# First cross layer of the first chunk, tile by tile in fp32 beside the attention

## The chip, the cores and the metric

One NeuronCore of one Trainium2 chip runs the whole kernel. The metric is the device time of one execution in microseconds. The kernel before takes 2108.87 us (median of 3 runs, 2108.66 to 2109.92). Engines by their short names: PE (TensorE, matrix multiplication), DVE (VectorE), ACT (ScalarE), POOL (GpSimd, here only issuing gathers), SP (SyncE, issuing weight loads).

## The reference

A ranking model over 2048 items, in float32. Each item has a target embedding (128), and a history of 50 rows gathered from a table of 91,718. What is computed:

```
target  = item_id_feat + gelu(ln(item_emb @ mm_w + mm_b))
x       = concat(t, seq, t - seq, t * seq)            # 50 history rows
scores  = relu(x @ aw1 + ab1) @ aw2 + ab2; masked; weights = softmax(scores)
hist    = sum(weights * seq)
sparse  = [like, view, item_id, item_img, hist]       # 5 fields of 128
se      = sparse * sigmoid(relu(mean(sparse) @ se_w1 + se_b1) @ se_w2 + se_b2)
dnn_in  = concat(se, (se_i @ bil_W_i) * se_j for i < j)  # 15 features of 128 = 1920
xc      = dnn_in
for i in 0, 1:
    xc  = dnn_in * (xc @ cross_K[i] + cross_bias[i]) + xc   # 1920 x 1920 matrices
h       = gelu(ln(xc @ w1 + b1)); h = gelu(ln(h @ w2 + b2))
out     = sigmoid(h @ w3 + b3)
```

## The kernel before

The 2048 items are 16 tiles of 128; four tiles make a chunk (`TILES`, line 22). Features lie on partitions, items along the free axis, so one matmul of a chunk has 512 columns. Each engine walks its own program of steps, written by `make_plan` (line 102): a `Step` says which product step runs and which pieces of the attention of later tiles lie beside it.

*Opening.* The attention of tiles 0 to 3 runs alone, one group of ten history rows a step (`opening_step`). For a group g in step s: PE transposes the ten gathered rows (`transposes`, `transposes2`), ACT copies them to SBUF (`copy_eT`), DVE multiplies by the target (`times_target`, L1116). In step s+1 PE computes the hidden layer (`hidden`, L528 and L532), DVE its maximum with the negative bias (`hidden_max`, L1130), and PE the scores (`score`, L539). In step s+2 DVE takes the running softmax maximum (`softmax_max`, L1138 to L1144), ACT the exponentials and ten weighings (`exps`, `weigh`, L821 to L829), DVE the sum over the ten rows (`history`, L1164 and L1167). After the last group come the tail pieces: `tail_fold` (L1172 to L1182), `tail_gate` and `tail_gate_apply` (L834, L1188 to L1190), the transposes of the five fields, the bilinear products (`tail_bilinear`, L567) and the pairs (`tail_pairs`, L1199). The next tile's head pieces are `head_aim` (L1093 to L1103), `head_turn`, `head_share` and `head_neg`. Each tile of chunk 0 is then split into a high and a low part, X0h and X0l (`tail_hi`, `tail_lo`), in fp32r.

*Chunks.* For each chunk, 30 product steps: 15 output column blocks n of the first layer, then 15 of the second. A step is three units of five 128x128 blocks (`KG` = 5, `UNITS` = 3), and each block is multiplied three times (`products`, L586 to L588: high by high, high by low, low by high). Each unit of the matrix, 320 KB, is streamed by SP into a ring of six (`raw`, `WRING`), split by ACT (`w_hi`, L870) and DVE (`w_lo`, L1225), and released by `w_free`. Two PSUM banks alternate (`BANKS`); DVE scales a finished block (`x_scale`, L1253) in the next step, which frees its bank, and splits the result for the next layer with ACT (`x_hi` L895, `x_lo` L1271). Between the units of a step stand the attention pieces of the next chunk's tiles: the groups of its four tiles start at steps 1, 7, 13 and 19 (`GROUP_STEPS`, line 81), and there one tile's ten rows are transposed at once (L503). In `step`, DVE's order is: softmax maximum, weight split, scale, hidden maximum, history, second split and `x_lo`, pairs, target product, third split, gate, fold, aim. ACT's is: exponentials, weighings, `x_hi`, copy of the transposed rows. Then follows the w1 stage of the chunk (`w1_products`, L638 to L640), in which the next chunk's features are reloaded from DRAM (`rows_load`), where ACT stored them (`tail_store`).

POOL gathers one row set of 128 items at a time: 50 for a tile's history into `e`, and 3 for its fields into `S`. `e` holds one tile; a group's place is gathered again once its `history` is done (`e_free`).

Of the kernel before, what the change touches and what calls it, by code (L numbers as in the profile page):

```python
# [12 lines left out]
P = 128  # L13
# [17 lines left out]
LAST = TILES[0] - 1  # L31
AHEAD = TILES[0] + 1
# [35 lines left out]
for _name, _n in (("g1", 4), ("lb1", 4), ("g2", 2), ("lb2", 2), ("w3", 2 * TPC * TPC), ("cb", 2 * FEATS), ("ab1t", 1), ("aw2h", 2)):  # L68
# [19 lines left out]
class Step:  # L88


    def __init__(self, chunk, k):
        self.chunk, self.k = chunk, k
        self.layer, self.n = (None, None) if chunk is None else divmod(k, FEATS)
        self.grp = self.open = self.summed = None
        self.fetch = self.aim = self.swing = self.share = self.neg = None
        self.fold = self.gate = self.lift = self.pair = None
        self.fc = TILES[chunk - 1] if chunk else 0

        self.sums = []


def make_plan():
    lead = 3
    open_steps = lead + sum(len(groups(t)) for t in range(TILES[0])) + 4
# [4 lines left out]
    for j in range(TILES[0]):  # L109
        where.append([lead + NG * j + g for g in range(len(groups(j)))])  # L110
    for c in range(1, CHUNKS):
        at = open_steps + STEPS * (c - 1)
        where += [[at + k for k in ks] for ks in GROUP_STEPS[TILES[c]]]
    for t, ks in enumerate(where):
        for g, k in enumerate(ks):
            plan[k].grp = plan[k + 1].open = plan[k + 2].summed = (t, g)

            plan[k + 3 if (t, g) == (LAST, len(ks) - 2) else k + 2].sums.append((t, g))
        s, last = ks[0], ks[-1]
        if t < TILES[0]:  # L120
# [6 lines left out]
        gate = last + 2 if t < TILES[0] else last + 3  # L127
# [3 lines left out]
    return plan[:open_steps], [plan[open_steps + STEPS * c:open_steps + STEPS * (c + 1)] for c in range(CHUNKS)]  # L131

# [12 lines left out]
def build(nc, idx_d, table_d, cate_d, embT_d, rows_d, cols_d, mmw_d, aw1_d, bil_d, kx_d, w1_d, w2_d, out_d, ntiles):  # L145
    assert sum(TILES) == ntiles
    with ExitStack() as ctx:
# [37 lines left out]
        X0h = sb("X0h", [P, TPC, FEATS, P], F32R)  # L185
        X1h = sb("X1h", [P, TPC, FEATS, P], F32R)
# [107 lines left out]
        raw_landed = [sem(f"raw_landed{i}") for i in range(WRING)]  # L294
        w_free = sem("w_free")
# [15 lines left out]
        dn_free = sem("dn_free")  # L311
# [44 lines left out]
        opening, chunks = make_plan()  # L356
        TOTAL = CHUNKS * STREAM
# [5 lines left out]
        def width(w):  # L363
            return KG * P if w % STREAM < BLOCKS else H1
# [43 lines left out]
        def _(sp):  # L408
# [11 lines left out]
            def source(w):  # L420
                b = w % STREAM
# [15 lines left out]
        def _(pool):  # L437
# [20 lines left out]
            for t in range(ntiles):  # L458
                for g, (first, n) in enumerate(groups(t)):
                    if g == 2 and t + 1 < ntiles and t != LAST:  # L460
                        if t == 0:
                            pool.wait_ge(idx_in, DMA)
# [14 lines left out]
                if t == LAST:  # L477
                    features(t + 1)
# [3 lines left out]
        def _(pe):  # L482
# [80 lines left out]
            def tail_bilinear():  # L563
                pe.wait_ge(seT_ready, 1).then_inc(seT_ready, -1)
                pe.wait_ge(bank4_free, 1).then_inc(bank4_free, -1)
                for i in range(4):
                    last = mm(mps[:, i * P:(i + 1) * P], bil[:, i, :], dn[:, i, :], start=True, stop=True)  # L567
# [3 lines left out]
            def products(c, layer, n, kg):  # L571
# [6 lines left out]
                w = c * STREAM + (layer * FEATS + n) * UNITS + kg  # L578
                low = raw_slot(w)
                pe.wait_ge(w_ready, 1).then_inc(w_ready, -1)  # L580
                for i in range(KG):
# [7 lines left out]
                    if i == 0:  # L589
# [3 lines left out]
                        if w:  # L593
                            m2.then_inc(w_free, 1)
# [23 lines left out]
            def w1_products(c):  # L618
# [5 lines left out]
                for k, b in [(k, b) for k in range(whole) for b in tiles]:  # L624
# [9 lines left out]
                    w = c * STREAM + BLOCKS + k  # L634
# [54 lines left out]
            def opening_step(p):  # L689
# [6 lines left out]
                if p.pair is not None:  # L696
                    tail_bilinear()
# [10 lines left out]
            def step(p):  # L708
                T, k = p.fc, p.k
                products(p.chunk, p.layer, p.n, 0)  # L710
# [4 lines left out]
                if p.pair is not None:  # L715
                    tail_bilinear()
# [3 lines left out]
                products(p.chunk, p.layer, p.n, 1)  # L720
# [9 lines left out]
                products(p.chunk, p.layer, p.n, 2)  # L730
# [12 lines left out]
            for p in opening:  # L743
                if p.lift == 0:
                    pe.wait_ge(late_in, 2 * DMA)
                opening_step(p)
            for c in range(CHUNKS):
# [19 lines left out]
        def _(act):  # L767
# [68 lines left out]
            def tail_copy(t, opened=False):  # L836
                if 0 < t <= TILES[0]:
                    act.wait_ge(dn_free, 1).then_inc(dn_free, -1)
                elif t:
                    act.wait_ge(dnn_stored, DMA * (t - TILES[0]))  # L840
                if opened:
                    act.wait_ge(tp2_ready, 1).then_inc(tp2_ready, -1)
                    done(af(dn[:, 0:FIELDS, :].rearrange("p s b -> p (s b)"), tps2, ACT.Copy))
                    act.sem_inc(tp2_free, 1)
                else:
                    act.wait_ge(tp_ready, 1).then_inc(tp_ready, -1)
                    done(af(dn[:, 0:FIELDS, :].rearrange("p s b -> p (s b)"), tps, ACT.Copy))
# [8 lines left out]
            def tail_hi(j):  # L856
                act.wait_ge(dn_full, 1).then_inc(dn_full, -1)
                a = FIELDS if j == LAST else 0
                af(X0h[:, j, a:FEATS, :], dn[:, a:FEATS, :], ACT.Copy).then_inc(hi_done, 1)

            def tail_hi_fields(j):
                af(X0h[:, j, 0:FIELDS, :], dn[:, 0:FIELDS, :], ACT.Copy).then_inc(hi_done, 1)


            def w_hi(w):
                rs, n = raw_slot(w), width(w)
                act.wait_ge(raw_landed[rs], DMA).then_inc(raw_landed[rs], -DMA)
                if w >= LOOK:
# [74 lines left out]
            def unit(c, b):  # L943

                if c * STREAM + b + LOOK < ENDING:
                    w_hi(c * STREAM + b + LOOK)

            def opening_step(p):
                if p.fetch is not None:
                    head_fetch(p.fetch)  # L950
                if p.lift is not None:
                    tail_copy(p.lift, opened=True)
                    if p.lift == LAST:
                        tail_hi_fields(p.lift)
# [11 lines left out]
                if p.pair is not None:  # L966
                    tail_hi(p.pair)

            def step(p):
# [10 lines left out]
                unit(c, 3 * k)  # L980
# [5 lines left out]
                if p.n or p.layer:  # L986
                    x_hi(*((c, p.layer, p.n - 1) if p.n else (c, 0, FEATS - 1)))
# [4 lines left out]
                unit(c, 3 * k + 1)  # L992
# [9 lines left out]
                unit(c, 3 * k + 2)  # L1002
                if p.pair is not None:
# [24 lines left out]
            for p in opening:  # L1028
                opening_step(p)
                if p.k == 6:  # L1030
                    for w in range(LOOK):
                        w_hi(w)
# [27 lines left out]
        def _(dve):  # L1060
# [133 lines left out]
            def tail_pairs():  # L1194
                dve.wait_ge(m_ready, 1).then_inc(m_ready, -1)
                at = FIELDS
                for i in range(4):
                    n = FIELDS - 1 - i
                    v.tensor_tensor(dn[:, at:at + n, :], dn[:, i + 1:FIELDS, :],  # L1199
# [5 lines left out]
                dve.sem_inc(dn_full, 1)  # L1205

            def tail_lo(j):
                a = FIELDS if j == LAST else 0
                dve.wait_ge(hi_done, 1).then_inc(hi_done, -1)
                hi = X0h[:, j, a:FEATS, :].bitcast(F32)  # L1210
                done(v.tensor_tensor(X0l[:, j, a:FEATS, :], dn[:, a:FEATS, :], hi, ALU.subtract))
                if j == LAST:
                    dve.sem_inc(x_ready, FEATS - FIELDS)
                dve.sem_inc(dn_free, 1)

            def tail_lo_fields(j):
                dve.wait_ge(hi_done, 1).then_inc(hi_done, -1)
                hi = X0h[:, j, 0:FIELDS, :].bitcast(F32)
                v.tensor_tensor(X0l[:, j, 0:FIELDS, :], dn[:, 0:FIELDS, :], hi, ALU.subtract).then_inc(x_ready, FIELDS)

# [23 lines left out]

            def x_sum(c, layer, n):
                T = TILES[c]
                v.tensor_tensor(fresh(c, layer, n), X0h[:, 0:T, n, :].bitcast(F32), X0l[:, 0:T, n, :].bitcast(F32),
                                ALU.add).then_inc(sum_done, 1)

            def x_scale(c, layer, n):  # L1250
                dve.wait_ge(sum_done, 1).then_inc(sum_done, -1)
# [21 lines left out]
            def unit(c, b):  # L1273
                if c * STREAM + b + LOOK < ENDING:
                    w_lo(c * STREAM + b + LOOK)

            def unit_out(c, b):
                if c * STREAM + b + LOOK < ENDING:
# [47 lines left out]
            def opening_step(p):  # L1326
# [8 lines left out]
                if p.pair is not None:  # L1335
                    if p.pair == LAST:
                        tail_lo_fields(p.pair)
                    tail_pairs()
# [8 lines left out]
                if p.pair is not None:  # L1347
                    tail_lo(p.pair)

            def step(p):  # L1350
                c, k, T = p.chunk, p.k, p.fc
                prev = (c, p.layer, p.n - 1) if p.n else (c, 0, FEATS - 1) if p.layer else None
# [3 lines left out]
                if prev:  # L1356
                    x_sum(*prev)
# [4 lines left out]
                unit(c, 3 * k)  # L1362
                if prev:
                    x_scale(*prev)
                unit_out(c, 3 * k)
# [4 lines left out]
                if prev:  # L1370
                    x_end(*prev)
# [10 lines left out]
                unit(c, 3 * k + 1)  # L1382
                if prev:
                    x_lo(*prev)
                unit_out(c, 3 * k + 1)
                if p.pair is not None:
                    tail_pairs()
# [3 lines left out]
                unit(c, 3 * k + 2)  # L1391
                unit_out(c, 3 * k + 2)
# [61 lines left out]
            for p in opening:  # L1454
                opening_step(p)
                if p.k == 6:
                    for w in range(LOOK):
                        w_lo(w)
                        w_out()
# [92 lines left out]
```

## Time and profile before

| | us |
|---|---|
| median of 3 runs | 2108.87 |
| the profiled execution | 2104.58 |
| its span, first to last instruction | 2102.6 |
| opening, to the first product of chunk 0 | 324.7 |
| chunk 0, first layer | 324.7 to 536.7 |
| chunk 0, second layer | 536.7 to 737.2 |
| rest (w1 stage of chunk 0, chunks 1 to 3, end) | 737.2 to 2102.6 |

| engine | busy us | share |
|---|---|---|
| PE | 1933.7 | 92% |
| DVE | 1336.6 | 64% |
| ACT | 903.2 | 43% |
| POOL | 894.0 | 43% |

The mean granted clock of TensorE over the span is 0.940 of full speed. A busy share is an average over the span; the stages differ, so the rows below are read stage by stage. An fp32 matmul stands in the trace as two records, an fp32r one and a transpose as one.

### The profile page before, as it was taken

Reading aid. Unit: us, or ns where it says so; the run is one execution under the profiler, and the core shown is the slowest. Engines: PE = TensorE matmul, PEld = TensorE weight load, DVE = VectorE, ACT = ScalarE, POOL = GpSimd, SP = SyncE. Lnnn points to the kernel's source line nnn. Section 1 sums busy time; section 2 is a strip of 40 time slices with the busy share of each in tenths; the row PEclk is TensorE's granted clock in tenths of the full one; section 3 lists DMA queues with packets and bytes.
Section 4 is the critical chain, followed back from the end, with each engine's and each line's share of the span. In section 5 each row is a group of like instructions: output and inputs, shape, how many; then the busy total and the mean of one; then the engine's idle time right before and its main releaser. Section 6 shows DMA issues by size and latency. Waiting matters only on the chain. (4 is left out here: it accounts for less than half of the span.)

```text
span 2102.6 us, 32483 instructions
## 1 busy us (share of the span) xinstructions
PE 1933.7 (92%) x9608; PEld 1519.9 (72%) x9608; DVE 1336.6 (64%) x2248; ACT 903.2 (43%) x1927; POOL 894.0 (43%) x854
## 2 busy tenths in 40 slices
PE   1665658999999999999999999999999999999997
PEld 1444436777777887777777887777777888888886
DVE  4464555667778756667778755667778654445553
ACT  1443443544445334664444235654445243322234
POOL 7777776555555621565655512556551000000000
PEclk6676558999999999999999999999999999999998
DMA  5112123334334452334434452334433353333320
GB/s 166 51 50 52 50 52 101 96 108 132 116 107 123 143 193 72 93 99 126 123 106 125 141 187 68 96 101 127 119 110 94 117 167 126 94 95 98 97 68 1
DMA packets 99676, 220.29 MB, mean 105 GB/s; under 512 B 21792, under 2 KB 27184, under 8 KB 99376
## 3 DMA queue, kind: packets, MB, share of 16 engines
q1 hardware_dynamic: 63072, 136.90, 21.4%
q0 software_dynamic: 27136, 55.63, 10.3%
q10 hardware_dynamic: 9296, 25.70, 3.3%
q8 instruction: 80, 1.31, 0.3%
q14 instruction: 92, 0.75, 0.1%
HBM read 205.29 MB, written 12.85 MB: 104 GB/s over the span
## 5 line engine op out<-in xcount | busy, mean ns | idle before, releaser
L445 POOL DMA_INDIRECT e<-in_item_table,idx_all x800 | 839.5, 1049 | 648.3 <-issue 301.0
L870 ACT ACTIVATE Wh<-raw 128x640 fp32r<-128x640 f32 (+1 forms) x411 | 293.8, 723 | 509.7 <-ACTq L869 508.0
L1225 DVE TENSOR_TENSOR Wl<-raw,Wh 128x640 fp32r<-128x640 f32 (+1 forms) x411 | 331.9, 807 | 279.1 <-DVEq L1224 277.7
L586 PE MATMUL psum<-X0h,Wh 128*128 128x512 f32 x900 | 361.4, 402 | 1.2 <-PEq L584 1.2
L586 PE MATMUL psum<-X1h,Wh 128*128 128x512 f32 x900 | 357.1, 397 | 0.0
L587 PE MATMUL psum<-X0l,Wh 128*128 128x512 f32 x900 | 351.4, 390 | 0.0
L588 PE MATMUL psum<-X0h,Wl 128*128 128x512 f32 x900 | 351.1, 390 | 0.0
L587 PE MATMUL psum<-X1l,Wh 128*128 128x512 f32 x900 | 350.9, 390 | 0.0
L588 PE MATMUL psum<-X1h,Wl 128*128 128x512 f32 x900 | 350.4, 389 | 0.0
L829 ACT ACTIVATE e<-e,pw 128x128 f32<-128x128 f32 x800 | 242.8, 388 | 15.3 <-ACTq L142 15.3
L586 PEld LDWEIGHTS psum<-X0h,Wh 128*128 128x128 f32 x900 | 169.4, 188 | 36.5 <-issue 3.3
L588 PEld LDWEIGHTS psum<-X0h,Wl 128*128 128x128 f32 x900 | 169.1, 188 | 36.8
L588 PEld LDWEIGHTS psum<-X1h,Wl 128*128 128x128 f32 x900 | 169.0, 188 | 36.1
L586 PEld LDWEIGHTS psum<-X1h,Wh 128*128 128x128 f32 x900 | 169.1, 188 | 34.5 <-issue 1.0
L587 PEld LDWEIGHTS psum<-X1l,Wh 128*128 128x128 f32 x900 | 169.2, 188 | 32.9
L587 PEld LDWEIGHTS psum<-X0l,Wh 128*128 128x128 f32 x900 | 169.6, 188 | 32.0
L1164 DVE TENSOR_REDUCE hist<-e 128x128 f32<-128x1280 f32 (+1 forms) x65 | 156.5, 2407 | 52.5 <-DVEq L1162 49.9
L528 PE MATMUL psum<-eT,A 128*64 128x512 f32 (+2 forms) x640 | 139.1, 516 | 18.9 <-PEq L522 18.5
L1116 DVE TENSOR_TENSOR teT<-eT,tT 128x1280 f32<-128x1280 f32 x79 | 117.4, 1487 | 41.2 <-DVEq L1114 41.2
L539 PEld LDWEIGHTS psum<-cols,hidT 128*128 128x128 f32 x800 | 113.5, 215 | 40.4 <-issue 36.6
L539 PE MATMUL psum<-cols,hidT 128*128 128x2 f32 x800 | 108.8, 261 | 33.8 <-PEq L537 33.6
L532 PE MATMUL psum<-teT,A 128*64 128x512 f32 (+2 forms) x640 | 134.3, 500 | 0.0
(159 smaller groups left out, 2169.8 us busy)
## 6 DMA issues: line engine op xcount, KB each, us to landing
raw<-in_cross_K SPq DMA_DIRECT2D x360, 320.0 KB, 2.9
raw<-in_w SPq DMA_DIRECT2D x51, 256.0 KB, 3.0
e<-in_item_table,idx_all POOLq DMA_INDIRECT x800, 2.5
dnn_scratch<-dn ACTq DMA_DIRECT2D x12, 960.0 KB, 4.4
x1f<-dnn_scratch ACTq DMA_DIRECT2D x3, 2048.0 KB, 9.8
x1f<-dnn_scratch ACTq DMA_DIRECT2D x3, 1792.0 KB, 17.0
e<-in_w SPq DMA_DIRECT2D x9, 256.0 KB, 4.7
dn<-in_embT SPq DMA_DIRECT2D x1, 1024.0 KB, 5.3
```

The lines of the kernel that those rows point to most:

```text
L445: nc.gpsimd.indirect_dma_start(out=dst, out_offset=None, in_=table, in_offset=bass.IndirectOffsetOnAxis(ap=idx_all[:, t, s:s + 1], axis=0) ...
L528: last = mm(hsum[u * HID:(u + 1) * HID, a:b], A12[:], eT[:, u, a:b], start=True, stop=False)
L532: last = mm(hsum[u * HID:(u + 1) * HID, a:b], A3[:], teT[:, u, a:b], start=False, stop=True)
L539: last = mm(to[:, 2 * s:2 * s + 2], hidT[:, s * P:(s + 1) * P], col("aw2h", 0, 2), start=True, stop=True)
L586: m0 = mm(out, wh, Xh[:, 0:T, k, :], start=(k == 0), stop=False)
L587: m1 = mm(out, wh, Xl[:, 0:T, k, :], start=False, stop=False)
L588: m2 = mm(out, wl, Xh[:, 0:T, k, :], start=False, stop=(k == FEATS - 1))
L829: last = af(x, x, ACT.Copy, scale=pw[:, g % 2, s:s + 1])
L870: af(Wh[:, split_slot(w), 0:n], raw[:, rs, 0:n], ACT.Copy).then_inc(hi_done, 1)
L1116: v.tensor_tensor(teT[:].rearrange("p u (s b) -> p (u s) b", b=P), eT[:].rearrange("p u (s b) -> p (u s) b", b=P), tT[:, par:par + 1, :].t ...
L1164: done(v.tensor_reduce(hist[:] if g else acc[:, par, :], x, AX.X, ALU.add))
L1225: v.tensor_tensor(Wl[:, rs, 0:n], raw[:, rs, 0:n], Wh[:, slot, 0:n].bitcast(F32), ALU.subtract).then_inc(lo_done, 1)
```

## The change

The opening now holds tile 0 alone. Three passes of 15 steps follow (`early`): pass a computes the first cross layer of tile a, in plain fp32 with one matmul of 128 columns a block, beside the attention of tile a+1, whose five groups stand in steps 0 to 4. Tile 3's first layer is computed in the same form in chunk 0's first 15 steps, and the groups of tiles 4 to 7 stand at steps 1, 8, 14 and 20 of chunk 0. Column blocks 0 to 7 of the first matrix are loaded once into `kept` (24 units), which later becomes X1h and X0h; blocks 8 to 14 are streamed through the ring in each of the four passes. The weights of these passes are not split. The results are written to x1f in fp32 and split for the second layer in chunk 0's steps 5 to 15 (`HALVES`). In chunk 0 the sums X0h + X0l fall away, since x0f holds the features. Tiles 0 to 7 are gathered without the waits after every five rows. The shortened last groups (`TAPER`) are now those of tile 0.

```diff
-LAST = TILES[0] - 1
-AHEAD = TILES[0] + 1
+OPEN = 1
+LAST = OPEN - 1
+AHEAD = TILES[0] + TILES[1]
...
+PASSES = TILES[0] - 1
+KEPT = 8
+LOOSE = (FEATS - KEPT) * UNITS
+SHIFT = PASSES * LOOSE - KEPT * UNITS
+WHOLE = SHIFT + FEATS * UNITS
+HALVES = {5: (0, 1), 6: (2, 3), 7: (4, 5), 8: (6, 7)}
+HALVES.update({k: (k - 1,) for k in range(9, FEATS)})
...
+    0: [[s + g for g in range(NG)] for s in (1, 8, 14, 20)],
...
+    early_steps = open_steps + PASSES * FEATS
     plan = [Step(None, k) for k in range(open_steps)]
+    plan += [Step(0, k, a) for a in range(PASSES) for k in range(FEATS)]
...
+    where += [[open_steps + FEATS * a + g for g in range(NG)] for a in range(PASSES)]
...
+            for b in range(KEPT * UNITS):
+                if b > 1:
+                    sp.wait_ge(kept_landed[b % 2], b // 2 * DMA)
+                n, kg = divmod(b, UNITS)
+                sp.dma_start(kept[:, n, kg * KG:(kg + 1) * KG, :].rearrange("p f b -> p (f b)"), kx_d[b]).then_inc(kept_landed[b % 2], DMA)
...
+            def solo_products(a, n, kg):
+                out = xps[:, bank(a, n), 0:P]
+                if kg == 0:
+                    pe.wait_ge(bank_free, 1).then_inc(bank_free, -1)
+                if n < KEPT:
+                    def block(i):
+                        return kept[:, n, kg * KG + i, :]
+                else:
+                    w = a * LOOSE + (n - KEPT) * UNITS + kg
+                    rs = raw_slot(w)
+                    pe.wait_ge(raw_landed[rs], DMA).then_inc(raw_landed[rs], -DMA)
+
+                    def block(i):
+                        return raw[:, rs, i * P:(i + 1) * P]
+                for i in range(KG):
+                    k = kg * KG + i
+                    if n == 0:
+                        pe.wait_ge(x_ready, 1).then_inc(x_ready, -1)
+                    last = mm(out, block(i), x0f[:, a, k, :], start=(k == 0), stop=(k == FEATS - 1))
+                    if i == 0 and n >= KEPT and w:
+                        last.then_inc(w_free, 1)
+                if kg == UNITS - 1:
+                    last.then_inc(mm_done, 1)
...
+            def solo_scale(a, n):
+                dve.wait_ge(mm_done, 1).then_inc(mm_done, -1)
+                v.scalar_tensor_tensor(out=x1f[:, a, n, :], in0=xps[:, bank(a, n), 0:P], scalar=col("cb", n), in1=x0f[:, a, n, :],
+                                       op0=ALU.add, op1=ALU.mult).then_inc(scaled, 1)
+
+            def solo_end(a, n):
+                dve.wait_ge(scaled, 1).then_inc(scaled, -1)
+                dve.sem_inc(bank_free, 1)
+                if a == PASSES and n >= TPC - 1:
+                    dve.sem_inc(xnew_ready, TPC if n == TPC - 1 else 1)
...
                 if p.summed:
                     softmax_max(*p.summed)
                 if T and k == 0:
                     h1_rest(c - 1)
-                unit(c, 3 * k)
-                if prev:
-                    x_scale(*prev)
-                unit_out(c, 3 * k)
+                if not p.early:
+                    unit(c, 3 * k)
+                if p.last:
+                    solo_scale(*p.last)
+                elif p.prev:
+                    x_scale(*p.prev)
+                if not p.early:
+                    unit_out(c, 3 * k)
...
```

## Rows read from the trace of the kernel before

**Rows 1.** Windows by stage: window, length; busy us (instructions) by engine; clock, DMA share, GB/s.

```profile
44.30:126.00 81.70, 51.95 (x257) 33.12 (x258) 42.59 (x80) 31.55 (x85) 63.25 (x61) 0.69 0.19 51
126.00:324.70 198.70, 117.97 (x537) 81.15 (x536) 111.56 (x208) 82.66 (x236) 152.81 (x151) 0.63 0.20 51
324.70:536.70 212.00, 210.77 (x1111) 165.12 (x1110) 139.38 (x227) 94.47 (x206) 122.49 (x118) 1.00 0.39 111
536.70:737.20 200.50, 199.86 (x1036) 158.30 (x1036) 153.12 (x252) 88.00 (x202) 116.96 (x111) 1.00 0.42 124
```

**Rows 2.** The page's groups, the gathers: count, busy us, mean ns, idle before.

```profile
L445 POOL DMA_INDIRECT e<-in_item_table,idx_all x800 | 839.5, 1049 | 648.3 <-issue 301.0
```

**Rows 3.** Timeline of DVE, start of the opening: start us, us, engine, line, operation.

```profile
61.05 0.22 DVE L1138 SCALAR_TENSOR_TENSOR sc<-psum,tiny,keep 128x10 f32<-128x10 f32 x1
...
77.44 0.29 DVE L1093 TENSOR_TENSOR tgt<-S 128x128 f32<-128x128 f32 x1 [0.31 <-DVEq L142]
...
80.77 0.23 DVE L1138 SCALAR_TENSOR_TENSOR sc<-psum,tiny,keep 128x10 f32<-128x10 f32 x1 [0.26 <-DVEq L1137]
...
102.91 0.23 DVE L1138 SCALAR_TENSOR_TENSOR sc<-psum,tiny,keep 128x10 f32<-128x10 f32 x1 [0.35 <-DVEq L1137]
...
112.03 0.23 DVE L1138 SCALAR_TENSOR_TENSOR sc<-psum,tiny,keep 128x10 f32<-128x10 f32 x1 [0.26 <-DVEq L1137]
```

**Rows 4.** Timeline of DVE, end of the opening, tile 3's last groups and tail.

```profile
297.78 0.23 DVE L1138 SCALAR_TENSOR_TENSOR sc<-psum,tiny,keep 128x10 f32<-128x10 f32 x1 [0.26 <-DVEq L1137]
...
306.30 0.22 DVE L1138 SCALAR_TENSOR_TENSOR sc<-psum,tiny,keep 128x6 f32<-128x6 f32 x1 [0.26 <-DVEq L1137]
...
309.24 0.22 DVE L1138 SCALAR_TENSOR_TENSOR sc<-psum,tiny,keep 128x4 f32<-128x4 f32 x1 [1.28 <-DVEq L1137]
...
315.79 0.28 DVE L1172 TENSOR_SCALAR S<-acc,tiny 128x128 f32<-128x128 f32 x1
...
318.44 0.17 DVE L1188 TENSOR_SCALAR tiny<-tiny 128x5 f32<-128x5 f32 x1 [0.62 <-DVEq L1187]
...
325.23 1.68 DVE L1199 TENSOR_TENSOR dn<-dn,psum 128x512 f32<-128x512 f32 x4 [0.71 <-DVEq L1195]
```

**Rows 5.** Timeline of PE at full clock: hidden, transposes, scores, bilinear products.

```profile
438.39 1.08 PE L528 MATMUL psum<-eT,A 128*64 128x512 f32 x4
...
440.70 1.31 PE L503 MATMUL psum<-ident,e 128*128 128x128 f32 x10
...
448.71 1.17 PE L539 MATMUL psum<-cols,hidT 128*128 128x2 f32 x10
...
719.24 1.05 PE L567 MATMUL psum<-dn,bil 128*128 128x128 f32 x8
720.05 0.48 PE L586 MATMUL psum<-X1h,Wh 128*128 128x512 f32 x1
```

**Rows 6.** Timeline of PE after a long idle: the same bilinear products.

```profile
323.04 2.04 PE L567 MATMUL psum<-dn,bil 128*128 128x128 f32 x8 [1.37 <-PEq L565]
```

**Rows 7.** Timeline of DVE and ACT in chunk 0's steps with attention.

```profile
445.61 0.69 DVE L1271 TENSOR_TENSOR X1l<-x1f,X1h 128x512 fp32r<-128x512 f32 x1
...
479.65 1.49 DVE L1116 TENSOR_TENSOR teT<-eT,tT 128x1280 f32<-128x1280 f32 x1 [0.44 <-DVEq L1114]
481.06 0.82 DVE L1225 TENSOR_TENSOR Wl<-raw,Wh 128x640 fp32r<-128x640 f32 x1
...
482.73 0.23 DVE L1138 SCALAR_TENSOR_TENSOR sc<-psum,tiny,keep 128x10 f32<-128x10 f32 x1
...
484.92 3.03 ACT L829 ACTIVATE e<-e,pw 128x128 f32<-128x128 f32 x10 [0.19 <-ACTq L142]
...
491.14 0.35 DVE L1167 SCALAR_TENSOR_TENSOR acc<-acc,corr,hist 128x128 f32<-128x128 f32 x1 [0.24 <-DVEq L142]
```

**Rows 8.** The page's DMA issues, and the DMA rate from 730 to 780 us.

```profile
raw<-in_cross_K SPq DMA_DIRECT2D x360, 320.0 KB, 2.9
...
GB/s 386 403 192 200 64 202 0 97 211 30 193 408 428 406 388 376 404 403 397 406 381 363 203 249 25 218 5 162 48 98 164 41 221 31 231 0 227 35 180 82
```

More of the change, by code:

```diff
@@ L103, in make_plan @@
     lead = 3
-    open_steps = lead + sum(len(groups(t)) for t in range(TILES[0])) + 4
+    open_steps = lead + sum(len(groups(t)) for t in range(OPEN)) + 4
+    early_steps = open_steps + PASSES * FEATS
     plan = [Step(None, k) for k in range(open_steps)]
+    plan += [Step(0, k, a) for a in range(PASSES) for k in range(FEATS)]
     for c in range(CHUNKS):
@@ L119, in make_plan @@
         s, last = ks[0], ks[-1]
[L120 removed]
+        if t < OPEN:
             fetch, aim, swing = max(s - 5, 0), s - 3, s - 2
@@ L294, in build @@
         raw_landed = [sem(f"raw_landed{i}") for i in range(WRING)]
+        kept_landed = [sem(f"kept_landed{i}") for i in range(2)]
         w_free = sem("w_free")
@@ L355, in build @@
         NCONST = 4
-        opening, chunks = make_plan()
-        TOTAL = CHUNKS * STREAM
+        opening, early, chunks = make_plan()
+        TOTAL = SHIFT + CHUNKS * STREAM
         def finals(k):
@@ L477, in _ @@
                 if t == LAST:
+                    pool.wait_ge(idx_in, DMA)
                     features(t + 1)
@@ L709, in step @@
                 T, k = p.fc, p.k
-                products(p.chunk, p.layer, p.n, 0)
+                products(p, 0)
                 if T and 2 <= k < T + 2:
@@ L715, in step @@
                 if p.pair is not None:
-                    tail_bilinear()
+                    tail_bilinear(p.pair)
                 if p.grp:
                     transposes10(*p.grp)
-                products(p.chunk, p.layer, p.n, 1)
+                products(p, 1)
                 if p.swing is not None:
@@ L728, in step @@
                     fc_w3(T)
-                products(p.chunk, p.layer, p.n, 2)
+                products(p, 2)
                 if T and 2 <= k < T + 2:
@@ L746, in _ @@
                 opening_step(p)
+            for i in range(2):
+                pe.wait_ge(kept_landed[i], KEPT * UNITS // 2 * DMA)
+            for p in early:
+                step(p)
             for c in range(CHUNKS):
@@ L985, in step @@
                     weigh(*p.summed)
-                if p.n or p.layer:
-                    x_hi(*((c, p.layer, p.n - 1) if p.n else (c, 0, FEATS - 1)))
+                for n in p.split:
+                    x_hi(c, p.prev[1] if p.prev else 0, n)
                 if p.grp:
@@ L1001, in step @@
                     fc_gelu2(pairs(T)[1])
-                unit(c, 3 * k + 2)
-                if p.pair is not None:
+                if not p.early:
+                    unit(c, 3 * k + 2)
+                if p.pair is not None and p.pair >= TILES[0]:
                     tail_store(p.pair)
@@ L1029, in _ @@
                 opening_step(p)
-                if p.k == 6:
-                    for w in range(LOOK):
-                        w_hi(w)
+            for p in early:
+                step(p)
             for c in range(CHUNKS):
@@ L1204, in tail_pairs @@
                 dve.sem_inc(bank4_free, 1)
[L1205 to L1219, printed above, removed]
+                if t < TILES[0]:
+                    dve.sem_inc(x_ready, FEATS)
+                else:
+                    dve.sem_inc(dn_full, 1)
             def w_lo(w):
@@ L1455, in _ @@
                 opening_step(p)
[L1456 to L1459, printed above, removed]
+            for p in early:
+                step(p)
             for c in range(CHUNKS):
```

145 lines of the change are left out of this document (81 added, 64 removed).

## The prediction

> **What bounds the kernel now.** The stage windows come first [rows 1]. The opening (to 324.7 us) is four tiles of attention with no cross layer: PE is busy 51.95 of 81.7 us and then 117.97 of 198.7 us, at a mean granted clock of 0.69 and 0.63. From 324.7 us PE is busy 210.77 of 212.0 us in the first layer and 199.86 of 200.5 us in the second, clock 1.00. So from 324.7 us on PE is the bound, and only work taken from behind that point into the opening's idle PE can gain. The opening is paced by the gathers: 53 a tile (50 rows, 3 features), 1049 ns each [rows 2]; its last three tiles took 198.7 us, 66.2 each, or 1.25 us from gather to gather. What a step costs when its rows have landed is seen at the opening's start and end, in the distances of the softmax maxima (L1138): 102.91 to 112.03, 297.78 to 306.30 [rows 3, 4].
>
> **The change, part by part.** I call 0 of a pass its first fp32 product, S its softmax maximum.
>
> *Fp32 products.* 225 products of 128 columns a tile replace, for chunk 0's first layer, 675 of 512 columns over four tiles. Before has this form in the bilinear products: 4 products are 8 records, 719.24 to the next matmul at 720.05, or 0.101 us a record; the 8 have length 1.05 us, the score's 10 have 1.17 [rows 5]. I take 0.107: 15 products, one step, are 3.2 us. Bounds are 0.101 (3.0 us) and 0.131, 1.05/8 (3.9 us). The row shows two records a product. The Trainium skill (FP8 and Floating Point Precision, TensorE Precision Notes) says true fp32 takes four passes through the array. If these were four records of 0.107 us, a step would be 6.4 us and the change some 130 us slower. The trace disagrees on the count of records, and I leave the rule at a chance of 0.02.
>
> *New opening.* One tile, in 13 steps; its last groups are now the short ones. Its first maximum stays at 61.05. The second comes 3.3 us sooner than 80.77, since the next tile's aim (L1093 at 77.44 and what follows) is moved to step 9: 77.4 [rows 3]. Two distances of 9.1 and one of 8.5 lead to 104.1, then 2.9 and 2 of the moved aim to 109.0. From the last maximum to the end of the pairs it was 325.23 + 1.68 - 309.24 = 17.7 us [rows 4], less the fields' split, 17.3: first product at 126.3. The first three weight splits, at step 6, are gone, and tile 1's gathers run on meanwhile (last landed near 140, needed near 160), so the gathers bound no pass.
>
> *One pass* (tile a's layer beside tile a+1's attention, groups in steps 0 to 4). PE's own work in a full step is 3.2 + hidden 2.3 (438.39 to 440.70) + transposes 1.0 + score 1.05 = 7.6 us [rows 5]. But DVE and ACT walk in a ring. DVE does the maximum, waits for ACT's exponentials and ten weighings (484.92 + 3.03 - 482.73 = 5.2 us), reduces (2.5), folds in (0.6 with its links), and in a step with a group multiplies by the target (L1116, 479.65 to 481.06 = 1.4); only then comes the next maximum [rows 7]. Here L1167 ends 8.8 us after L1138; the hidden maximum, late in that step, will be early, so I take 8.6 us without and 10.0 with a group. Before, 10.2 us of products a step hid this ring, the products now hide only 3.2. Steps 0 and 1 are paced by PE: first maximum at 12.2. Then 10.0 x 3 + 8.6 (steps 2 to 5) = 50.8, step 6 8.6 and the tail's fold 2.1 (315.79 to 318.09, the ACT exponent before 318.44 [rows 4]): 61.5. Two PSUM banks let PE be one product step ahead of DVE: step 8 waits for step 6's scale, behind this fold, to 62.0, after 6 us of idle. Steps 8 to 14 are then 7 x 3.21, a turn 0.5, bilinear 0.9 and its wait 0.1, next target and share 0.7: 86.7. After an idle of this kind the clock is at its lower level: 8 bilinear records take 2.04 in place of 1.05 us [rows 6]; I add 1.6. A pass is 88.3 us, three are 264.9, and chunk 0 begins at 391.2. That is 66.5 us later than now.
>
> *Chunk 0's first layer* (tile 3 alone, groups of tile 4 in steps 1 to 5, of tile 5 in 8 to 12, tile 6 from 14). First maximum (step 3) at 16.0. Ten ring steps follow: five of tile 4, which add the aim 3.2 once, six low splits of 0.65 (L1271 in rows 7) and the fold 2.1, put step 8 at 72.4; its target product comes at 76.2, and PE's hidden, transposes and score bring tile 5's first maximum to 83.6 (0.5 for the clock). Step 10 has pairs 1.7 and aim 3.2: 15.6; steps 11 and 12 are 10.7 with one split, 13 is 9.3: 129.9. Layer 1's first product waits for that step's scale, to 131.7. Its first hidden waits for tile 6's target product in DVE's step 14, 6.2 us more. The layer took 212.0 us [rows 1], so this gives back 212.0 - 131.7 - 6.2 = 74.1 us.
>
> *Chunk 0's second layer.* Products as before; one group more lies in it (nine in place of eight), 4.4 us [rows 5]: 204.9 for 200.5. The sums X0h + X0l go, hidden beside PE. Later chunks are alike.
>
> *Transfers.* 24 kept blocks load in the opening, two in flight at 2.9 us to landing [rows 8]: 24 x 2.9 / 2 = 35 us, before 45, beside the images; I take 1 us there (0 to 4). In a pass 21 loose blocks of 320 KB go in seven steps: 6.9 MB in 23 us, six of them ahead, so 4.9 MB are 215 GB/s beside the gathers' 51. The DMA reached 386 to 428 GB/s in later stretches [rows 8]: hidden, at most 3 us a pass. Tile 7's store is now in the layer's last step, and chunk 1's reload waits for it: 1 us (0 to 3). Gathers in tens for tiles 5 to 7 are nothing: POOL has slack.
>
> **Sum.** 66.5 - 74.1 + 4.4 + 1 + 1 = -1.2 us. The profiled execution lies 2.0 us above its span (2104.58 against 2102.6); it goes to 2103.4. The median shown is 2108.87, 4.3 above that execution: 2107.7 us. There are 25 ring steps (five in each pass, ten in chunk 0), so 0.2 us in one of them is 5 us in the sum.
>
> **The rivals.**
> A, the ring is shorter, PE paces more. With PE's own 7.6 and 6.4 us in place of 10.0 and 8.6, 25 steps give 25 x 2.3 = 57 us back. For it: ACT starts soon after the maximum. Against: each term is a row, and DVE's order is fixed. At half, -29: 2079 us.
> B, slower: the granted clock stays low in the passes. In the opening PE, busy 59 to 64%, had 0.63 to 0.69. PE at 1.2 GHz needs about 14 us in a full step in place of the ring's 10 (products 6.4, hidden 3.9, score 2.2, transposes 1.3), and 3.2 us more in each of nine others. Whole: 3 x (3 x 4 + 9 x 3.2) = 122 us; at a third, 2149 us; it decides the sign from a twentieth (6 us) on. Against: PE is busy 72 of 88 us, and whatever slows it closes its gaps.
> C, slower: the hand-overs in the tail of a pass (fold, gate, bank, bilinear) or the loose blocks are late, 4 to 6 us a pass, as the same tail of tile 3 took 16.0 us from its last maximum to its pairs, 309.24 to 325.23 [rows 4], for 11 us of work by my count of its operations: +15, 2123 us.
> D, cheaper records. The Trainium skill (TensorE: Matmul & The Clock Gate, Back-to-back issue gap) gives 81 ns for 128 columns sustained, 0.77 us a step less, 30 us in all, an estimate. As a mechanism from rows: at 0.101 us a step is 3.0, the some 40 steps paced by PE give 8 us, 2100 us. The score's records, two columns wide, are no shorter than 0.1 us, so the weight load sets it, and no run here shows 81 ns.
>
> **How the numbers follow.** Forecast 0.46, A 0.22, B 0.10, C 0.14, D 0.06, four passes 0.02. A measurement of this kernel tells about 0.2%, 4.2 us, from no change. The forecast's own range is 2093 to 2122: 0.4 us either way in 25 ring steps is 10, a record of 0.101 is -8, and a third of the way to 0.131 with the transfers' bounds some +12, not all at once; it falls 0.15 faster, 0.17 same, 0.14 slower. With A and half or more of D on the faster side, B, C and four passes on the slower: 0.41, 0.20, 0.39. The range 2081 to 2137 leaves half of A and most of B out.
>
> **What would show it.** The first fp32 product of 128 columns at 126; the passes' firsts 88 us apart; L1138's successor distances of 10.0 in a pass; a PE gap of 6 us at step 8; the first 512-column product of layer 1 near 523 and w1's first near 736 (737.2 before). Passes of 76 us would be A, a clock below 0.9 in them B, over 92 us at full clock C. The forecast is wrong if the w1 stage begins more than 10 us from 736.

## The result and the profile after

The changed kernel takes 2120.92 us (median of 5, 2119.06 to 2124.34), the kernel before beside it 2108.66 (median of 5). The ratio is 1.0064, 95% interval 1.0051 to 1.0078: slower by 0.64%. The forecast was 2107.7 us and no change. Stage windows of the kernel after, columns as in [rows 1]: end of the opening, the three passes, chunk 0's two layers, the rest.

```profile
44.00:129.60 85.60, 40.82 (x203) 26.66 (x204) 39.04 (x85) 28.68 (x84) 63.79 (x65) 0.64 0.36 105
129.60:222.70 93.10, 81.16 (x649) 73.73 (x650) 40.32 (x82) 24.90 (x72) 68.93 (x68) 0.94 0.37 111
222.70:314.90 92.20, 79.84 (x652) 72.17 (x650) 40.78 (x83) 24.91 (x72) 52.95 (x54) 0.96 0.38 117
314.90:407.10 92.20, 81.66 (x644) 72.78 (x644) 40.46 (x82) 24.62 (x71) 53.38 (x53) 0.93 0.37 112
407.10:544.20 137.10, 111.61 (x850) 92.03 (x848) 78.31 (x149) 55.45 (x153) 85.09 (x83) 0.91 0.35 102
544.20:755.50 211.30, 207.12 (x1069) 162.61 (x1070) 153.66 (x255) 94.16 (x213) 135.44 (x129) 0.98 0.42 120
755.50:2117.30 1361.80, 1343.46 (x6644) 1075.23 (x6642) 871.13 (x1416) 602.16 (x1194) 392.46 (x370) 0.99 0.37 110
```

The first layer of chunk 0 took 212.0 us before [rows 1] and takes 137.1 now, 74.9 less, but it begins 82.4 us later, at 407.1 in place of 324.7. The second layer with its first wait takes 211.5 in place of 200.5 us, so the w1 stage begins at 755.7 instead of 737.2. The part behind it is 3.8 us shorter, and the span grows by 14.7 us (2102.6 to 2117.3). The granted clock averages 0.94, 0.96 and 0.93 in the passes. The profiled execution took 2119.17 us.

The timeline of PE in the first pass shows how a step with attention and the hand-over to step 8 look (start us, us, line, count; "x30" are one step's 15 products).

```profile
167.64 2.40 PE L628 MATMUL psum<-x0f,kept 128*128 128x128 f32 x20
169.87 1.18 PE L577 MATMUL psum<-cols,hidT 128*128 128x2 f32 x10
170.91 1.36 PE L628 MATMUL psum<-x0f,kept 128*128 128x128 f32 x10
174.19 1.08 PE L566 MATMUL psum<-eT,A 128*64 128x512 f32 x4 [1.92 <-PEq L560]
...
178.83 1.18 PE L577 MATMUL psum<-cols,hidT 128*128 128x2 f32 x10
179.86 3.59 PE L628 MATMUL psum<-x0f,kept 128*128 128x128 f32 x30
...
194.49 5.88 PE L628 MATMUL psum<-x0f,raw 128*128 128x128 f32 x30 [6.48 <-PEq L620]
200.21 0.71 PE L598 MATMUL psum<-ident,S 128*128 128x128 f32 x5
```

In the full steps shown PE idles 1.92 us before the hidden layer: it waits for DVE's target product. Before step 8 it idles 6.48 us, and the 15 products behind that idle take 5.88 us where 3.59 is the full-clock time. What ends that idle is DVE's scale of product 6, behind the history and the fold; PE starts 0.45 us after its end. A late weight block is not the cause: between 180 and 197.5 us SP issues none, since its ring is full. Timeline of DVE:

```profile
193.69 0.35 DVE L1294 SCALAR_TENSOR_TENSOR x1f<-psum,cols,x0f 128x128 f32<-128x128 f32 x1 [0.70 <-DVEq L1293]
```

The softmax maxima (L1196 now, L1138 before) in the same pass, timeline of DVE:

```profile
153.97 0.22 DVE L1196 SCALAR_TENSOR_TENSOR sc<-psum,tiny,keep 128x10 f32<-128x10 f32 x1
...
163.96 0.22 DVE L1196 SCALAR_TENSOR_TENSOR sc<-psum,tiny,keep 128x10 f32<-128x10 f32 x1
...
173.96 0.22 DVE L1196 SCALAR_TENSOR_TENSOR sc<-psum,tiny,keep 128x10 f32<-128x10 f32 x1
...
182.54 0.23 DVE L1196 SCALAR_TENSOR_TENSOR sc<-psum,tiny,keep 128x10 f32<-128x10 f32 x1 [0.26 <-DVEq L1195]
```

They are 10.0 us apart with a group and 8.6 without, to the tenth what the prediction took from [rows 7]. Only the first distance of each pass is shorter, 9.3 us.

### The profile page after: what moved, and what is told of

It reads as the page before. It is cut to its first block and busy times, and to the rows that moved or that the text cites. A ratio compares the mean times of both kernels' runs of the same rounds, so it can differ in the third digit from the quotient of the medians.

```text
span 2117.3 us, 34645 instructions
## 1 busy us (share of the span) xinstructions
PE 1951.3 (92%) x10733; PEld 1580.7 (75%) x10733; DVE 1281.9 (61%) x2213; ACT 859.7 (41%) x1862; POOL 884.1 (42%) x854
## 3 DMA queue, kind: packets, MB, share of 16 engines
q0 software_dynamic: 27136, 55.63, 10.2%
## 5 line engine op out<-in xcount | busy, mean ns | idle before, releaser
L1272 DVE TENSOR_TENSOR Wl<-raw,Wh 128x640 fp32r<-128x640 f32 (+1 forms) x366 | 295.1, 806 | 259.7 <-DVEq L1271 257.8
L930 ACT ACTIVATE Wh<-raw 128x640 fp32r<-128x640 f32 (+1 forms) x366 | 261.1, 721 | 448.3 <-ACTq L929 447.0
L653 PE MATMUL psum<-X0h,Wh 128*128 128x512 f32 x675 | 270.4, 401 | 0.0
L654 PE MATMUL psum<-X0l,Wh 128*128 128x512 f32 x675 | 263.2, 390 | 0.0
L655 PE MATMUL psum<-X0h,Wl 128*128 128x512 f32 x675 | 263.2, 390 | 0.0
L1222 DVE TENSOR_REDUCE hist<-e 128x128 f32<-128x1280 f32 (+1 forms) x65 | 155.6, 2394 | 60.9 <-DVEq L1220 60.9
L655 PEld LDWEIGHTS psum<-X0h,Wl 128*128 128x128 f32 x675 | 126.7, 188 | 27.4
L653 PEld LDWEIGHTS psum<-X0h,Wh 128*128 128x128 f32 x675 | 126.8, 188 | 26.3 <-issue 1.4
L654 PEld LDWEIGHTS psum<-X0l,Wh 128*128 128x128 f32 x675 | 127.0, 188 | 24.1
L566 PEld LDWEIGHTS psum<-eT,A 128*64 128x64 f32 x640 | 43.2, 145 | 114.2 <-issue 113.3
L1188 DVE TENSOR_TENSOR hidT<-psum,negT 128x640 f32<-128x640 f32 (+1 forms) x81 | 66.1, 816 | 101.5 <-DVEq L1187 96.5
## 6 DMA issues: line engine op xcount, KB each, us to landing
x1f<-dnn_scratch ACTq DMA_DIRECT2D x3, 1792.0 KB, 14.7
```

The lines of the kernel that those rows point to most:

```text
L566: last = mm(hsum[u * HID:(u + 1) * HID, a:b], A12[:], eT[:, u, a:b], start=True, stop=False)
L653: m0 = mm(out, wh, Xh[:, 0:T, k, :], start=(k == 0), stop=False)
L654: m1 = mm(out, wh, Xl[:, 0:T, k, :], start=False, stop=False)
L655: m2 = mm(out, wl, Xh[:, 0:T, k, :], start=False, stop=(k == FEATS - 1))
L930: af(Wh[:, split_slot(w), 0:n], raw[:, rs, 0:n], ACT.Copy).then_inc(hi_done, 1)
L1188: v.tensor_tensor(hidT[:, 0:n * P].rearrange("p (s b) -> p s b", b=P), hsum[:, 0:n * P].rearrange("p (s b) -> p s b", b=P), negT[:, par:pa ...
```

## The experiments

Base of all is the kernel after. The length of a pass is compared by its first maximum: from one pass's to the next's (for the third, to tile 4's) it is 91.0, 92.1 and 96.0 us in the kernel after. The third distance holds one more product step than a pass. Theory R: a ring of DVE and ACT (10.0 us for a group) paces the steps with attention. F: DVE's hand-over of PSUM banks behind history and fold makes the idle before step 8. K: the kept loads delay the opening.

**Groups two steps apart.**

```diff
-    where += [[open_steps + FEATS * a + g for g in range(NG)] for a in range(PASSES)]
+    where += [[open_steps + FEATS * a + 2 * g for g in range(NG)] for a in range(PASSES)]
```

> The groups of the three passes stand in steps 0, 2, 4, 6, 8 instead of 0 to 4; nothing else. Theory R (the DVE and ACT ring of 10.0 us per group holds PE, and the fold holds step 8): two product steps and one group are 2 x 3.42 + 4.6 = 11.4 us of PE work, more than the ring, so PE paces the passes: softmax maxima 11.4 us apart, a pass 15 x 3.42 + 5 x 4.6 + 2.3 = 77 us instead of 93.8, no idle of 6 us before step 8, the whole 50 us shorter, some 2067 us in span and 2071 in time. Rival B (PE or its clock sets the passes whatever the order): a pass stays at 92 to 96, time within 10 us of 2120.9. Rival G (gathers): a pass not under 66.3 us, so it would not show here.

Measured 2173.86 us, ratio to before 1.0304 (1.0287 to 1.0321): 53 us slower than the change, the opposite of what I expected. The timeline of PE in its first pass:

```profile
153.39 1.97 PE L566 MATMUL psum<-eT,A 128*64 128x512 f32 x4 [3.92 <-PEq L560]
...
172.09 1.72 PE L566 MATMUL psum<-eT,A 128*64 128x512 f32 x4 [4.66 <-PEq L560]
...
189.92 1.97 PE L566 MATMUL psum<-eT,A 128*64 128x512 f32 x4 [4.66 <-PEq L560]
```

The hidden layers stand 18 to 19 us apart, with an idle of 3.9 and then 4.7 us before each. With groups in successive steps, PE makes group g's scores while DVE and ACT walk the ring of group g-1. Two steps apart, the target product of group g stands behind the history of g-1 in the same step, and g's hidden layer, scores and maximum all follow it. From the maximum at 161.92 us to the end of the target product at 171.94 it is 10.0 us, the ring, and from there to the next maximum at 179.75 another 7.8, PE's part: they are in series. Part of the latter is the lower clock, as the four hidden records take 1.72 to 1.97 us instead of 1.08. I had counted the work per step and not who waits for whom. Rival B's 92 to 96 us whatever the order falls, since the passes became some 111 us long; rival G was not tested by this. R is neither shown nor refuted by the time, but the new distance, 17.6 to 19.0 us between maxima in this pass, is ring plus PE's part.

**Four of ten weighings** (the other six are left out for tiles 1 to 3).

```diff
-                for s in range(2 * n):
+                for s in range(4 if 1 <= t <= PASSES else 2 * n):
```

> Left out: six of the ten weighings of each group of tiles 1 to 3 (4 are done), so ACT's part of the ring is 1.8 us shorter in the passes. Theory R: maxima in the passes 8.2 us apart instead of 10.0 in steps with a group (PE's own 8.0 to 8.5 then takes over) and 6.8 to 8 instead of 8.6 without; a pass 6 to 9 us shorter, in all 18 to 27 us less. Rival (ACT is not on the path, PE or DVE alone is): pass and time unchanged.

Measured 2101.6 us in one run, 19 less than the change. Timeline of DVE in a step with a group:

```profile
164.94 0.22 DVE L1196 SCALAR_TENSOR_TENSOR sc<-psum,tiny,keep 128x10 f32<-128x10 f32 x1
...
167.69 0.82 DVE L1188 TENSOR_TENSOR hidT<-psum,negT 128x640 f32<-128x640 f32 x1 [1.16 <-DVEq L1187]
...
173.54 0.22 DVE L1196 SCALAR_TENSOR_TENSOR sc<-psum,tiny,keep 128x10 f32<-128x10 f32 x1
```

Its maxima stand 8.6 us apart with a group (8.2 expected) and 7.2 without; the three distances of the passes fell to 85.0, 85.8 and 88.0 us, 20 us in all, while the opening happened to be 2.8 us later. ACT's weighings are on the path, as R says. DVE's wait for PE's hidden layer (1.16 us) is in both kernels; what is gone is the wait of 1.66 us for ACT before the reduction.

**64 columns** (the other half of the items is left out of the fp32 products).

```diff
-                    last = mm(out, block(i), x0f[:, a, k, :], start=(k == 0), stop=(k == FEATS - 1))
+                    last = mm(out[:, 0:P // 2], block(i), x0f[:, a, k, 0:P // 2], start=(k == 0), stop=(k == FEATS - 1))
```

> Left out: the second 64 of the 128 items of each fp32 product of the first cross layer in the passes and in chunk 0. One record is 0.111 to 0.114 us now. Theory W (the load of 128x128 weights paces a record): still 0.107 to 0.114, passes unchanged within 2 us. Rival C (the moving columns pace it): near 0.06 us a record, a product step 1.8 instead of 3.42 us; the ten steps of a pass that PE paces give 16 us a pass, about 50 us in all.

Measured 2162.0 us in one run, 41 more, for half the columns. Timeline of PE, in the first and in the third pass:

```profile
208.10 18.36 PE L628 MATMUL psum<-x0f,raw 128*128 128x64 f32 x160
...
400.81 36.37 PE L628 MATMUL psum<-x0f,raw 128*128 128x64 f32 x170
```

At full clock a record takes 18.36/160 = 0.115 us, as with 128 columns (106 in 12.00 us, 0.113): the columns do not pace it. That leaves the weight load and a fixed cost of each record. The hidden layer of the kernel after decides between them, as its last records have 128 columns too, but weights 64 wide (timeline of PE, full clock):

```profile
165.93 0.42 PE L566 MATMUL psum<-eT,A 128*64 128x128 f32 x4
166.15 0.42 PE L570 MATMUL psum<-teT,A 128*64 128x128 f32 x4
166.49 1.31 PE L541 MATMUL psum<-ident,e 128*128 128x128 f32 x10
```

From 165.93 to 166.49 us these are 8 records in 0.56 us, 0.070 each. With half the weights a record is shorter, so no fixed cost makes the 0.113: on the record theory W holds, and my 0.107 was too low. Its "passes unchanged within 2 us" missed. In the third pass 170 records take 36.37 us, 0.214 each, with PE busy throughout: the clock stayed at its lower level, which neither theory foresaw. The three passes of this kernel, columns as in [rows 1]:

```profile
128.90:228.70 99.80, 91.54 (x649) 81.33 (x650) 40.59 (x82) 25.14 (x72) 68.54 (x68) 0.80 0.36 108
228.70:324.60 95.90, 87.83 (x651) 78.46 (x649) 40.95 (x83) 25.06 (x72) 52.27 (x53) 0.84 0.37 113
324.60:437.00 112.40, 104.55 (x644) 94.37 (x644) 40.14 (x81) 24.85 (x71) 51.92 (x53) 0.71 0.34 93
```

For as many records PE is busy 88 to 105 us a pass, against 80 to 82 in the kernel after, at a clock of 0.71 to 0.84 against 0.93 to 0.96.

**Kept loads later**, first behind the image store, then behind the fetch of tile 0's image row.

```diff
+            sp.wait_ge(img_stored, DMA)      # first; in the second kernel: sp.wait_ge(img_landed[0], DMA)
             for b in range(KEPT * UNITS):
```

> The 24 kept loads wait until the image features are stored (about 39 us), nothing else. Theory K (these loads beside the images make the opening 3.3 us late): tile 0's first softmax maximum goes from 63.71 back to 61.1 us and the first fp32 product from 129.6 to about 127, if the loads, then ending near 95, are done in time; whole 2 to 3 us less. Rival: maximum stays at 63.7 and something in the plan of the opening is the cause.

> The 24 kept loads wait until tile 0's image row has been fetched back (img_landed, about 44 us); with the wait on the store alone the fetch still stood beside them and the maximum stayed at 63.8. Theory K: store and fetch now both run without these loads, tile 0's first softmax maximum falls to 61.1 and the first fp32 product to 127; the loads end near 92. Rival: it stays at 63.7, and the kept loads are not the cause.

Behind the store alone (2118.5 us in one run) the first maximum stayed at 63.8 us: the store was back in its time (issued 36.98, fetch issued 41.60, as 36.74 and 41.34 before, while the kernel after has 36.25 and 43.46), but the fetch now met the loads. With the loads behind the fetch, timeline of DVE, the first maximum:

```profile
60.69 0.22 DVE L1197 SCALAR_TENSOR_TENSOR sc<-psum,tiny,keep 128x10 f32<-128x10 f32 x1
```

It is back at 60.7 (61.05 in [rows 3]) and the first fp32 product comes at 127.5 instead of 129.6. One run took 2115.75 us. K holds: the loads cost the opening 2 to 3 us, through two transfers of the images. The other kernels bear it out: the first maximum comes at 60.3 to 60.9 us in all four with the loads behind the fetch, and at 63.0 to 66.5 in the six that start them at once.

**Shared weighing.** DVE does four of the ten in the passes and in chunk 0's first layer.

```diff
-                    weigh(*p.summed)
+                    weigh(*p.summed, GRP - SHARED if p.solo is not None else GRP)      # ACT, SHARED = 4
...
+                if p.summed and p.solo is not None:
+                    weigh_rest(*p.summed)                                              # DVE, behind hidden_max
                 if p.summed:
                     history(*p.summed)
```

> In the passes and in chunk 0's first layer DVE does four of the ten weighings of a group, in the time in which it waits for ACT; nothing is left out. Theory R (ring of DVE and ACT): ACT's part falls by 4 x 0.29 = 1.2 us, DVE's four (0.3 us each) fit in its wait, so maxima stand 8.9 us apart instead of 10.0 in steps with a group and 7.5 to 8 instead of 8.6 without; five such steps in each of three passes and ten in chunk 0: 20 to 28 us less, 2093 to 2101. Rival (DVE has no free time there, as its work grows by 25 x 4 x 0.3 = 30 us): no gain or up to 10 us more.

Measured 2122.42 us, ratio to before 1.0075 (1.0055 to 1.0095): no gain. Timeline of DVE (first) and of ACT in one step of this kernel:

```profile
167.61 0.22 DVE L1197 SCALAR_TENSOR_TENSOR sc<-psum,tiny,keep 128x10 f32<-128x10 f32 x1
...
170.35 0.82 DVE L1189 TENSOR_TENSOR hidT<-psum,negT 128x640 f32<-128x640 f32 x1 [1.17 <-DVEq L1188]
171.10 0.86 DVE L1222 TENSOR_SCALAR e<-e,pw 128x128 f32<-128x128 f32 x4
...
172.70 2.37 DVE L1231 TENSOR_REDUCE hist<-e 128x128 f32<-128x1280 f32 x1 [0.26 <-DVEq L1229]
```

```profile
169.79 1.86 ACT L900 ACTIVATE e<-e,pw 128x128 f32<-128x128 f32 x6 [0.19 <-ACTq L171]
```

ACT is done at 171.65, as planned, but DVE's four stand behind the hidden maximum, which waits for PE, and the reduction starts at 172.70. Distances with a group are mostly 9.7 to 10.3 us, but 11.4 once in each pass, where PE's hidden layer ran at the lower clock (1.97 or 1.98 instead of 1.08 us). In the step without a group at 177.32, where the clock was low too, the hidden maximum came only at 181.44 and the reduction at 183.78, and the distance is 9.7 instead of 8.6. These steps take back what the others gained.

**Own scale and a later tail.** DVE scales product 6 before it waits for the last weighings, each later product in its own step; fold, gate, field transposes and pairs move to steps 7, 8, 10 and 11.

```diff
+            if early is not None and self.n > NG + 1:
+                self.last = (self.solo, self.n)
...
+        if OPEN <= t < TILES[0]:
+            fold, gate, lift = last + 3, last + 4, last + 6
...
+                if p.early and p.n == NG + 1:
+                    solo_scale(p.solo, p.n)
+                    solo_end(p.solo, p.n)
                 if p.summed:
                     history(*p.summed)
```

> In a pass DVE scales product 6 before it waits for the last weighings, scales each later product in its own step, and the tail comes later (fold in step 7, gate 8, transposes 10, pairs 11); same work. Theory F (the idle of 5.3 to 6.5 us before step 8, and the slow clock after it, come from DVE's two-bank hand-over behind history and fold): the idle falls under 1.5 us, step 8 starts 55 to 60 us after the pass's first product instead of 63 to 65, a pass is 83 to 86 us instead of 92 to 96, all three 25 to 30 us less, about 2093 us. Rival (the late tail itself holds PE, before the field transposes): the idle moves to step 10, a pass 90 or more, 2110 to 2120.

Measured 2097.69 us, ratio to before 0.9958 (0.9943 to 0.9972): 23 us under the change, with the same work. The same place of the first pass, timeline of PE:

```profile
185.28 3.59 PE L633 MATMUL psum<-x0f,kept 128*128 128x128 f32 x30 [0.97 <-PEq L618]
188.70 3.51 PE L633 MATMUL psum<-x0f,raw 128*128 128x128 f32 x30
192.78 6.94 PE L633 MATMUL psum<-x0f,raw 128*128 128x128 f32 x60 [0.57 <-PEq L625]
199.56 0.71 PE L603 MATMUL psum<-ident,S 128*128 128x128 f32 x5
```

The idle of 6.48 us is gone, step 8's products take 3.51 in place of 5.88 us, and the first maxima of the passes are 83.4 and 84.2 us apart (145.26, 228.68, 312.92) against 91.0 and 92.1, and the third distance is 87.0 against 96.0. F holds: the wait and the slow clock behind it were worth 8 to 9 us a pass. The scale's place and the later tail were not tried one without the other, so how much each gives is not shown.

**Together, and the order put right.** The last one differs from "all three" only in that `weigh_rest` stands before `hidden_max`.

> All three: shared weighing, own scale with the later tail, kept loads after the fetch. If the ring, the hand-over and the opening are separate terms they add: 20 to 28, 25 to 30 and 2 us, together 45 to 58 us under 2120.9: 2063 to 2075, which is faster than the kernel before (2109) by 1.6 to 2.2%. Rival (PE's own 15 x 3.42 + 5 x 4.6 + 2.3 = 77 us a pass is reached early, and clock or products take the rest): passes stay over 85 and the sum at 2085 or more.

> Own scale with the later tail, and kept loads after the fetch; no shared weighing. If the shared weighing of all three brought nothing: 2092 to 2096, the same as all three within 3 us, maxima 10.0 apart. If it brought its 0.3 us in 25 steps: 2099 to 2102.

> As all three, but DVE's four weighings stand before its hidden maximum. Theory R2 (the ring is right, and the shared weighing failed since DVE's four stood behind the hidden maximum, which waits for PE, so that they ended as late as ACT's ten had): they now run while PE computes the hidden layer, ACT's six end 4.1 us after the maximum, and maxima stand 8.9 to 9.1 us apart with a group, 7.5 to 8 without: against all three 3 x 4 us in the passes and about 8 in chunk 0, 2070 to 2080. Rival (what DVE weighs costs it more than ACT gains, wherever it stands): distances stay at 9.7, time within 3 us of 2094.

| kernel | us, median | ratio to before, 95% |
|---|---|---|
| own scale and kept loads later | 2094.53 | 0.9935 (0.9921 to 0.9948) |
| the same and shared weighing behind the hidden maximum | 2094.01 | 0.9937 (0.9920 to 0.9953) |
| the same and shared weighing before it | 2081.60 | 0.9876 (0.9860 to 0.9891) |

All three together missed its 2063 to 2075, since the shared weighing brought nothing there; before the hidden maximum it brings 12.9 us (2081.6 us, where 2070 to 2080 were expected). Timeline of DVE in the first pass of that last kernel:

```profile
150.20 0.22 DVE L1203 SCALAR_TENSOR_TENSOR sc<-psum,tiny,keep 128x10 f32<-128x10 f32 x1
...
152.34 0.88 DVE L1228 TENSOR_SCALAR e<-e,pw 128x128 f32<-128x128 f32 x4 [0.56 <-ACTq L900]
153.48 0.82 DVE L1195 TENSOR_TENSOR hidT<-psum,negT 128x640 f32<-128x640 f32 x1 [0.26 <-DVEq L1194]
...
159.32 0.22 DVE L1203 SCALAR_TENSOR_TENSOR sc<-psum,tiny,keep 128x10 f32<-128x10 f32 x1
```

Maxima are 9.1 us apart here (10.3 and 9.5 in one step of each later pass), the weighings end before the hidden maximum can start, and in stretches of 80 us of its passes PE is now busy 76.8 to 77.7 us:

```profile
206.00:286.00 80.00, 77.70 (x646) 69.10 (x645) 44.81 (x101) 19.41 (x52) 51.32 (x53) 0.98 0.42 128
286.00:366.00 80.00, 76.75 (x650) 69.27 (x649) 45.06 (x101) 19.29 (x52) 51.33 (x53) 1.00 0.42 131
```

Columns are as in [rows 1]. R is shown: a block taken from behind the wait to before it, the same work, and "all three" becomes 12.4 us faster, 0.5 us in each of some 25 ring steps. This version is 1.2% faster than the kernel before.

## Why the prediction was wrong, step by step

| term | forecast us | measured us | off |
|---|---|---|---|
| first fp32 product | 126.3 | 129.6 | +3.3 |
| three passes | 264.9 | 277.5 | +12.6 |
| chunk 0, first layer | 131.7 | 137.1 | +5.4 |
| second layer with its first wait | 211.1 | 211.5 | +0.4 |
| start delays, counted apart | 2.0 | in the above | -2.0 |
| from the w1 stage on | 1365.4 | 1361.6 | -3.8 |

The offs sum to 15.9 us, which is 2117.3 against the forecast span of 2101.4.

*The mechanism was right.* The ring of 10.0 and 8.6 us and PE's idle before step 8 (forecast 6, measured 5.3 to 6.5) came as worked out, and so did the wait before layer 1's first hidden layer (6.2 forecast; 4.1 in the trace, and the records behind it at the lower clock). What stands ahead of chunk 0 grows by about as much as its first layer gets shorter, and the change moves little. The w1 stage was said to begin at 736 within 10 us; it began at 755.7, so by its own test the forecast failed.

*The term that failed is "a pass is 88.3 us"*, measured 93.1, 92.2 and 92.2, together 12.6 us too much. What failed in it are its stretches that PE paces, not the ring:

| part of a pass | forecast us | measured us, passes 1 to 3 |
|---|---|---|
| to the first maximum | 12.2 | 15.1, 13.0, 12.9 |
| first to last maximum | 38.6 | 37.8, 38.2, 38.6 |
| last maximum to step 8 | 11.2 | 12.0, 11.6, 11.6 |
| steps 8 to 14 | 26.3 | 28.2, 29.4, 29.1 |

A record was taken as 0.107 us, between the two rows I had [rows 5]; it takes 0.111 to 0.114, so a step is 3.35 to 3.42 us and not 3.21, 1.0 to 1.5 us over the seven steps from 8 on. The lower clock behind the idle costs 2.3 to 2.9 us (5.88 to 6.43 against 3.51 to 3.59 for 30 records) and not 1.6. The first pass also begins at the lower clock: its first ten records take 2.48 us and not 1.36, and its ten transposes 2.34 and not 1.25. The third pass has one more low stretch at 357 to 363 us, where the hidden layer's records take 1.98 instead of 1.08 us and the next maximum stands 9.3 instead of 8.6 us off, and a late weight block costs 0.3 to 0.6 us in passes two and three. Each is small and nearly all have one sign: the working held only the waits that I had found.

*The second term that failed is chunk 0's first layer*, forecast 5.4 us too short. Up to step 8's target product it came as forecast (76.6 us after its start, 76.2 forecast). Then PE's hidden layer ran largely at the lower clock, 3.9 us where 2.3 were counted, and tile 5's first maximum came at 86.9 instead of 83.6. At its end layer 1's first product was to wait for DVE's scale only, 1.8 us behind the last maximum. It came 3.9 us behind it, at 544.2, as PE had products of step 14 until 543.7. No run takes these two apart further.

*The opening* was 3.3 us late, of which the kept loads are 2 to 3 us; I had taken 1, in bounds of 0 to 4. The rest of it stays open. The 3.8 us gained from the w1 stage on lie in chunk 2, in one profiled execution each, and may be its chance; no run tells.

*The rivals.* C (15 us more, 2123 us) gave the number that came, by a partly wrong way: the hand-overs of the tail stood where the forecast had them, and record and clock made the surplus. A, PE pacing the steps, did not occur, but two reorderings go some way towards it. B fell, with 0.93 to 0.96 in the passes, though short stretches at the lower clock make a good part of the surplus. D's 0.101 us fell too. Four passes fell as well: a product shows as two records and takes 0.228 us, where four of 0.107 would be 0.43. That is how the Trainium skill's rule of true fp32 in four passes (FP8 and Floating Point Precision, TensorE Precision Notes) looks in this trace: not as four records, and not in the time that I gave it. The Trainium skill's 81 ns for 128 columns (TensorE: Matmul & The Clock Gate, Back-to-back issue gap) is reached by no fp32 record with 128x128 weights in these runs; the measured 0.113 decides.

## What to carry to other kernels

When work is moved beside a chain on other engines, compute the chain's own period first: before, 10.2 us of products per step hid a DVE and ACT ring of 10 us, and 3.4 us no longer do. Then look at what stands in front of each hand-over in the in-order queue: a scale placed before a wait, with the tail's steps moved later, gave 8 us a pass; a block of four operations placed before a wait gave 12 us in all, and the same block behind it nothing. A sum that balances 66 us against 74 has its sign in the small terms, and those that one has not seen are seldom negative.

## What the runs showed of the hardware

A stream of fp32 products with 128x128 weights runs at 0.111 to 0.115 us a record, two records a product, with 128 columns and with 64 alike; with weights half as wide and 128 columns, 8 records took 0.56 us, 0.070 each. With 64 columns the granted clock averaged 0.80, 0.84 and 0.71 in the three passes, and one stretch of 170 records ran wholly at 0.214 us, the level of 1.2 GHz, although PE was not idle in it: 41 us lost by halving the columns, in one execution. Why the clock stayed low there no run settles. With 128 columns the clock came back within the first 30 records behind an idle of 6 us.
